# The first-pixel load moved behind store 0, load 10 behind store 1, and two halves fewer stored in thirds

## Chip, core, metric

The kernel runs on one NeuronCore of a Trainium2 chip. The metric is the device time of one execution in microseconds; lower is better. The engines are PE (TensorE), DVE (VectorE), ACT (ScalarE), POOL (GpSimd) and SP (SyncE, which here only issues DMAs and waits).

## What is computed

The input `x` is (32, 128, 96, 96) in float32: 32 images of 128 channels. A group norm (32 groups of 4 channels) is followed by a small dynamic convolution, and the result is added to `x`:

```python
g = _gn(x)                                              # group norm, 4 channels a group
f = relu(conv1x1(g, w1, b1))                            # 128 -> 32 channels
pooled = g.reshape(N, C, 3, 32, 3, 32).max(axis=(3, 5)) # 3x3 block maxima
k = relu(conv1x1(pooled, w1, b1))
W_dyn = wk * k + bk                                     # a 3x3 depthwise kernel per image
y = depthwise_conv3x3(f, W_dyn, padding=1) + b_adap
out = x + conv1x1(y, w_fuse, b_fuse)                    # 32 -> 128 channels
```

Every byte of `x` is read once (151 MB) and every byte of the output written once (151 MB).

## The kernel before

**Halves and slots.** Each image is cut into two halves of 48 rows, so that there are `STEPS` = 64 halves. The channels are the 128 partitions, and a half is 128 x 4608 float32, 2304 KB. `x_sb` holds five images, which is ten slots of a half (`SLOTS` = 10). A half is loaded into its slot, all statistics, maxima and convolutions read it there, the result is added into it in place, and it is stored from there. Half h + 10 can be loaded only when the store of half h has landed.

**The steps.** The compute engines run a loop over steps t. In step t half t goes through the first convolution and the depthwise stage, half t - 1 through the last convolution (`conv_c`, three groups) and the additions on DVE (`add`, three groups, L501), and half t + 3 (`AHEAD` = 3) through its maxima on DVE (`strip_maximum`, L462), sums on POOL (L307) and squares on ACT (L374). Each addition raises `c_added` by one.

**The queue of SP.** All loads and stores are issued by SP, in program order. First the strips of halves 0 and 1, the weights and the halves 2 to 8 in two parts each, then the load of `pixels`, then half 9, which waits for `totalled` (its slot serves as scratch before). Then comes a loop over h: `store(h)` waits for the three additions of half h, and a `load` waits until the slot's store has landed. Load 10 stands directly behind store 0. From store 2 on, load h + 9 stands behind store h: it waits for store h - 1, so one store is always issued after the one that the load waits for. The last `GROUPED` = 4 halves are stored in three groups each (128 x 4 x 384 float32, 768 KB), each group as soon as its addition is done.

**The first pixels.** The squares are taken around a reference value per channel group, made from the first pixel of each image. For the images below `REFS` = 3, PE averages the first pixel from the loaded half (`sum_ref`, L624); for all later ones it is done at once from `pixels`, a 128 x 32 tile gathered from DRAM by one DMA of single values of 4 bytes (L259 issues it, L621 reads it). `sum_ref(m)` is called in step t = 2(m - 2), so the pixels are first read in step 2, between the second and the third addition of half 1. DVE copies the result out in `take_ref`.

Of the kernel before, what the change touches and what calls it, by code (L numbers as in the profile page):

```python
# [19 lines left out]
STEPS = HALVES * N  # L20
HPIX = PIX // HALVES
HROWS = HGT // HALVES
SLOTS = NX * HALVES
# [16 lines left out]


GROUPS = 3
GROUPED = 4
GPIX = CPIX // GROUPS


# [8 lines left out]
EARLY = 4  # L55


REFS = 3

BOX = TAPS  # L60
KILL = -(2.0 ** 126)
# [5 lines left out]
def conv_kernel(nc, x_d, w1_d, vec_d, wf_d, const_d, tapsel_d, out_d):  # L67
# [4 lines left out]
    with ctx:  # L72
        def sb(name, shape, dt=f32):
            return ctx.enter_context(nc.sbuf_tensor(name, shape, dt))

        def sem(name):
            return ctx.enter_context(nc.semaphore(name))
# [30 lines left out]
        pixels = sb("pixels", [P, N])  # L108
# [24 lines left out]
        pixels_loaded = sem("pixels_loaded")  # L133
# [32 lines left out]
        def wait(eng, s, value):  # L166
            if value > 0:
                eng.wait_ge(s, value)


        def half(h):
            i, k = (h // HALVES) % NX, h % HALVES
            return x_sb[:, i, k * HPIX:(k + 1) * HPIX]
# [5 lines left out]
        def dram(ap, h):  # L179
            k = h % HALVES  # L180
            return ap[h // HALVES, :, k * HPIX:(k + 1) * HPIX]
# [5 lines left out]
        def in_parts(h):  # L187
            return h < SLOTS or h >= STEPS - PARTED
# [20 lines left out]
        def strip(h, j):  # L209
            return half(h)[:, j * SPIX:(j + 1) * SPIX]  # L210

        def group(h, g):
            return half(h).rearrange("p (q w) -> p q w", q=CHUNKS)[:, :, g * GPIX:(g + 1) * GPIX]
# [6 lines left out]
        def stored(h):  # L220
            return 16 * (h // SLOTS + (GROUPS if h >= STEPS - GROUPED else 1))

        block = ctx.enter_context(nc.Block())

        @block.sync
        def _(sp):
            def load(h):
                if h >= SLOTS:
                    sp.wait_ge(x_stored[h % SLOTS], stored(h - SLOTS))
                if in_parts(h):  # L230
                    sp.dma_start(half(h)[:, 0:UPPER * WID], dram(x_d, h)[:, 0:UPPER * WID]  # L231
                                 ).then_inc(x_loaded[h % SLOTS], 16)
                    sp.dma_start(half(h)[:, UPPER * WID:HPIX], dram(x_d, h)[:, UPPER * WID:HPIX]  # L233
                                 ).then_inc(x_loaded_low[h % SLOTS], 16)
                else:
                    sp.dma_start(half(h), dram(x_d, h)).then_inc(x_loaded[h % SLOTS], 16)  # L236

            def store(h):
                sp.wait_ge(c_added, GROUPS * (h + 1))
                sp.dma_start(dram(out_d, h), half(h)).then_inc(x_stored[h % SLOTS], 16)  # L240

            def store_group(h, g):
                sp.wait_ge(c_added, GROUPS * h + g + 1)
                to = dram(out_d, h).rearrange("p (q w) -> p q w", q=CHUNKS)[:, :, g * GPIX:(g + 1) * GPIX]
                sp.dma_start(to, group(h, g)).then_inc(x_stored[h % SLOTS], 16)

            for h in range(HALVES):
                for j in range(3):
                    sp.dma_start(strip(h, j), dram(x_d, h)[:, j * SPIX:(j + 1) * SPIX]
                                 ).then_inc(x_first[3 * h + j], 16)  # L250
            sp.dma_start(vec_sb[:], vec_d).then_inc(w_loaded, 16)
            sp.dma_start(wf_sb[:], wf_d).then_inc(w_loaded, 16)
            sp.dma_start(w1_sb[:], w1_d).then_inc(w_loaded, 16)
            sp.dma_start(const_sb[:, SEL:NCONST], const_d[:, SEL:NCONST]).then_inc(w_loaded, 16)
            sp.dma_start(tapsel[:], tapsel_d).then_inc(w_loaded, 16)
            for h in range(HALVES, SLOTS - 1):
                load(h)
            with nc.allow_non_contiguous_dma(reason="the first pixel of each image"):
                sp.dma_start(pixels[:], x_d.rearrange("n p w -> p n w")[:, :, 0]).then_inc(pixels_loaded, 16)  # L259
            sp.wait_ge(totalled, HALVES)  # L260
            load(SLOTS - 1)

            for h in range(STEPS - GROUPED):
                store(h)
                if h == 0:
                    load(SLOTS)
                elif 1 < h and h - 1 + SLOTS < STEPS:
                    load(h - 1 + SLOTS)
            for h in range(STEPS - GROUPED, STEPS):
                for g in range(GROUPS):  # L270
                    store_group(h, g)
            for h in range(STEPS - SLOTS, STEPS):
                sp.wait_ge(x_stored[h % SLOTS], stored(h))
# [88 lines left out]
        def _(act):  # L362
# [4 lines left out]
            def square(h, j):  # L367
                m, p = h // HALVES, SQUARES * (h % HALVES) + j
                here(act, h, HROWS // SQUARES * j, HROWS // SQUARES * (j + 1))
                if p == 0:  # L370
                    act.wait_ge(ref_ready, min(m, REFS) + 1)
                    wait(act, stat_summed, m - 1)
# [64 lines left out]
        def _(dve):  # L437
# [33 lines left out]
            def take_ref(m):  # L471
                dve.wait_ge(ref_summed, m + 1)
                end = N if m == REFS else m + 1
                nc.vector.tensor_copy(ref[:, m:end], ref_ps[:, m:end]).then_inc(ref_ready, 1)
# [7 lines left out]
            def take_gates(n):  # L482
                dve.wait_ge(gates_summed, n + 1)
                nc.vector.scalar_tensor_tensor(fbias[:], gate_of(n)[:, TAPS:TAPS + 1], -1.0, b1, ALU.mult,
                                               ALU.add).then_inc(fbias_ready, 1)
                dve.wait_ge(fbias_ready, n + 1)
                g = gate_of(n)[0:CM, 0:TAPS].rearrange("p (q k) -> p q k", q=1).to_broadcast([CM, CHUNKS, TAPS])
                at = tapsel[:, :].rearrange("p (q k) -> p q k", q=CHUNKS)[:, :, 0:TAPS]
                nc.vector.tensor_scalar(at, g, fbias[0:CM, :], 0.0, ALU.add, ALU.max  # L489
                                        ).then_inc(tapsel_ready, 1)  # L490
# [32 lines left out]
            for t in range(STEPS + 1):  # L523
# [21 lines left out]
                if k == 1 and 1 < n + 1 < N:  # L545
                    take_gates(n + 1)
                if k == 0 and n + 2 <= REFS:
                    take_ref(n + 2)
# [8 lines left out]
        def _(pe):  # L557
# [60 lines left out]
            def sum_ref(m):  # L618
                if m == REFS:
                    pe.wait_ge(pixels_loaded, 16)  # L620
                    nc.tensor.matmul(ref_ps, avg4, pixels[:], start=True, stop=True).then_inc(ref_summed, 1)  # L621
                else:
                    here(pe, HALVES * m, 0, 1)
                    nc.tensor.matmul(ref_ps[:, m:m + 1], avg4, x_sb[:, m % NX, 0:1], start=True, stop=True  # L624
                                     ).then_inc(ref_summed, 1)
# [10 lines left out]
            def sum_gates(n):  # L636
                pe.wait_ge(fold_ready, n + 1)
                pe.wait_ge(pooled_ready, n + 1)
                nc.tensor.matmul(gate_of(n), w1_fold[:, n % 2, :], pooled[:, n % 2, 0:TAPS + 1], start=True,  # L639
                                 stop=True).then_inc(gates_summed, 1)  # L640
# [22 lines left out]
            for t in range(STEPS + 1):  # L663
# [8 lines left out]
                if k == 0 and n < N:  # L672
                    pe.wait_ge(tapsel_ready, n + 1)
                if k == 1 and n + 2 <= REFS:
                    pe.wait_ge(ref_ready, n + 3)
# [20 lines left out]
                if k == 1 and 1 < n + 1 < N:  # L696
                    sum_gates(n + 1)
                if k == 0 and n + 2 <= REFS:
                    sum_ref(n + 2)
# [58 lines left out]
```

## Time and profile before

| | |
|---|---|
| time of the runs, median (lowest to highest) | 739.31 us (738.78 to 740.6), 3 runs |
| the profiled execution, its own time | 738.8 us |
| its span from first to last instruction | 736.9 us |
| mean granted TensorE clock over the span | 0.988 |
| bytes moved by DMA | 303.53 MB, mean 412 GB/s |
| busy: DVE, PE, ACT, POOL | 93%, 86%, 78%, 78% |

The profile covers one execution. The span leaves out 1.9 us that the time of that execution holds. The digits of a line of slices are tenths of a slice of 18.4 us. The DMA share is the mean over the 16 DMA engines of the core: a share of 0.07 is about one engine of sixteen.

### The profile page before, as it was taken

What the parts mean: (1) busy time and instruction counts of PE and PEld (TensorE: products, weight loads), DVE (VectorE), ACT (ScalarE), POOL (GpSimd) and SP (SyncE); (2) the same over time, 40 slices, a digit from 0 to 9 for tenths busy, and PEclk for the clock granted to TensorE, in tenths of its full rate; (3) what the DMA queues carried; (4) which work ended last, traced back from release to release, by engine and by line L of the source; (5) the groups of instructions that cost most, each with busy time, mean ns of one, the idle gap of its engine ahead of it and who ended that gap; (6) DMA issues with size and microseconds to landing.
All of it is one profiled execution on the core that took longest, in us unless ns stands there. A gap on an engine that the chain in (4) does not pass through costs nothing.

```text
span 736.9 us, 14302 instructions
## 1 busy us (share of the span) xinstructions
PE 630.1 (86%) x5738; PEld 260.6 (35%) x5738; DVE 683.8 (93%) x554; ACT 573.9 (78%) x702; POOL 574.0 (78%) x421
## 2 busy tenths in 40 slices
PE   1897989899999988998999898888888888989991
PEld 0333333333433333333333333333333333333330
DVE  6797999999999999999999999999999999999863
ACT  6776988888889888888888787887787877888630
POOL 6887889888888898888888887777977778897500
PEclk9998999999999999999999999999999999999997
DMA  9997999999999999999999999999999999999987
GB/s 357 423 404 261 380 422 427 425 427 429 427 428 428 429 429 428 430 430 429 430 430 430 426 425 429 424 425 426 425 417 427 426 419 406 423 417 424 427 336 270
DMA packets 31346, 303.53 MB, mean 412 GB/s; under 512 B 6768, under 2 KB 13232, under 8 KB 14128
## 3 DMA queue, kind: packets, MB, share of 16 engines
q1 hardware_dynamic: 31136, 302.48, 98.3%
q8 instruction: 46, 0.75, 0.4%
q14 instruction: 20, 0.16, 0.1%
q10 hardware_dynamic: 144, 0.13, 0.1%
HBM read 151.60 MB, written 150.99 MB: 411 GB/s over the span
## 4 chain that ended last, share of the span: by engine, by line
DVE 40%; DMA 39%; issue 9%; PE 4%; SPq 4%; POOL 1%; ACT 0%; DVEq 0%; POOLq 0%; ACTq 0%
DMA x_out<-x_sb 33%; DVE x_sb L501 21%; DVE strip_max L462 17%; DMA pixels<-x_in 4%; DMA x_sb<-x_in 2%; SPq L231 2%; SPq L233 1%; PE c_ps L613 1%; PE ab_ps L573 1%; POOL sums L307 1%; PE ab_ps L590 1%; PE ab_ps L601 1%; DVE tapw L494 1%; DVE tapsel L489 1%; SPq L236 0%
## 5 line engine op out<-in xcount | busy, mean ns | idle before, releaser
L501 DVE SCALAR_TENSOR_TENSOR x_sb<-c_ps,zbias,x_sb 128x1536 f32<-128x1536 f32 x190 | 342.1, 1801 | 7.3 <-PE c_ps L613 7.3
L462 DVE TENSOR_REDUCE strip_max<-x_sb 128x3 f32<-128x1536 f32 x192 | 332.5, 1735 | 0.3 <-DMA x_sb<-x_in 0.3
L307 POOL TENSOR_TENSOR sums<-sums,x_sb 128x1152 f32<-128x1152 f32 x120 | 317.2, 2644 | 13.2 <-POOL sums L307 0.4
L374 ACT ACTIVATE squares<-x_sb,ref 128x2304 bf16<-128x2304 f32 x128 | 282.5, 2207 | 22.1 <-DMA x_sb<-x_in 20.3
L613 PE MATMUL c_ps<-fields,tapw 32*128 32x384 f32 x1520 | 182.5, 533 | 16.8 <-DVE x_sb L501 15.2
L307 POOL TENSOR_TENSOR sums<-x_sb 128x1152 f32<-128x1152 f32 x60 | 159.8, 2663 | 42.4 <-DMA x_sb<-x_in 42.4
L573 PE MATMUL ab_ps<-x_sb,w_fold 128*32 128x480 f32 (+2 forms) x1536 | 159.0, 540 | 15.3 <-ACT fields L410 13.4
L398 ACT ACTIVATE f_sb<-ab_ps,fbias 128x480 f32<-128x480 f32 (+1 forms) x192 | 118.3, 633 | 63.2 <-PE ab_ps L573 58.6
L590 PE MATMUL ab_ps<-f_sb,stw 128*32 128x392 f32 x1152 | 139.4, 497 | 4.1 <-ACT f_sb L398 4.1
L601 PE MATMUL ab_ps<-s_sb,const_sb 32*128 32x384 f32 x1152 | 136.5, 485 | 5.7 <-ACT s_sb L405 5.6
L613 PEld LDWEIGHTS c_ps<-fields,tapw 32*128 32x128 f32 x1520 | 65.0, 184 | 84.6 <-DVE x_sb L501 82.8
L601 PEld LDWEIGHTS ab_ps<-s_sb,const_sb 32*128 32x128 f32 x1152 | 73.7, 184 | 59.4 <-ACT s_sb L405 18.8
L573 PEld LDWEIGHTS ab_ps<-x_sb,w_fold 128*32 128x32 f32 x1536 | 54.9, 110 | 99.5 <-issue 61.1
L410 ACT ACTIVATE fields<-ab_ps 128x1152 f32<-128x1152 f32 x64 | 71.8, 1121 | 17.1 <-PE ab_ps L601 15.6
L389 ACT ACTIVATE sums<-sums 128x1152 f32<-128x1152 f32 x60 | 69.3, 1155 | 18.2 <-POOL sums L307 18.0
L590 PEld LDWEIGHTS ab_ps<-f_sb,stw 128*32 128x32 f32 x1152 | 41.3, 109 | 92.8 <-issue 54.3
L405 ACT ACTIVATE s_sb<-ab_ps 96x392 f32<-96x392 f32 x64 | 31.3, 489 | 22.2 <-PE ab_ps L590 22.0
L329 POOL TENSOR_TENSOR sm<-pooled,ref 128x1 f32<-128x1 f32 x32 | 6.1, 191 | 41.2 <-DVE pooled L478 41.1
L639 PE MATMUL c_ps<-pooled,w_fold 128*128 128x10 f32 x62 | 12.0, 267 | 16.1 <-DVE x_sb L501 15.1
L287 POOL TENSOR_TENSOR x_sb<-x_sb 128x1152 f32<-128x1152 f32 x8 | 20.9, 2643 | 6.0 <-DMA x_sb<-x_in 6.0
L374 ACT ACTIVATION_READ_ACCUMULATOR squares<-x_sb,ref 128x1 f32 x128 | 24.2, 189 | 0.0
L644 PE MATMUL c_ps<-wf_sb,tapsel 32*128 32x128 f32 x64 | 15.0, 315 | 10.0 <-DVE x_sb L501 10.0
(54 smaller groups left out, 222.8 us busy)
## 6 DMA issues: line engine op xcount, KB each, us to landing
x_out<-x_sb SPq DMA_DIRECT2D x60, 2304.0 KB, 22.0
x_sb<-x_in SPq DMA_DIRECT2D x50, 2304.0 KB, 16.7
x_sb<-x_in SPq DMA_DIRECT2D x24, 1152.0 KB, 18.0
x_out<-x_sb SPq DMA_DIRECT2D x12, 768.0 KB, 10.9
x_sb<-x_in SPq DMA_DIRECT2D x6, 768.0 KB, 8.4
const_sb<-const_in SPq DMA_DIRECT2D x1, 352.5 KB, 10.6
const_sb<-const_in ACTq DMA_DIRECT2D x1, 128.0 KB, 5.0
w_sb<-w_in SPq DMA_DIRECT2D x1, 64.0 KB, 10.8
```

Source lines behind the costliest of these rows:

```text
L307: nc.gpsimd.tensor_tensor(to, quarter(h, 0) if j == 1 else to, quarter(h, j), ALU.add).then_inc(summed, 1)
L374: nc.scalar.activation(squares[:], half(h)[:, j * QPIX:(j + 1) * QPIX], ACT.Square, bias=ref[:, m:m + 1], scale=-1.0, accum_out=stats_of(m ...
L389: nc.scalar.activation(part, part, ACT.Copy, accum_out=stats_of(h // HALVES)[:, h % HALVES:h % HALVES + 1]).then_inc(totalled, 1)
L398: nc.scalar.activation(f_sb[:, r:r + rows, 1:1 + WID], ab_ps[:, u, 0:rows * WID].rearrange("p (r w) -> p r w", w=WID), ACT.Relu, bias=fbia ...
L405: nc.scalar.activation(s_sb[rows], ab_ps[rows, 3, 0:SW].rearrange("p (r w) -> p r w", w=FW), ACT.Copy).then_inc(st_ready, 1)
L410: nc.scalar.activation(fields[t % 2][:].rearrange("p (c w) -> p c w", c=PIECES), ab_ps[:, 0:PIECES, 0:TPIX], ACT.Copy).then_inc(fields_rea ...
L462: nc.vector.tensor_reduce(strip_max[:, p, :], blocks, AX.XY, ALU.max).then_inc(maxed, 1)
L501: nc.vector.scalar_tensor_tensor(part, c_banks(h, g)[:, :, 0:GPIX], zbias[:], part, ALU.add, ALU.add).then_inc(c_added, 1)
L573: last = nc.tensor.matmul(out[:, at:end], w1_fold[:, n % 2, 0:CM], x_sb[:, n % NX, lo * WID:hi * WID], start=True, stop=True)
L590: last = nc.tensor.matmul(ab_ps[32 * c:32 * c + 32, 3, 0:SW].rearrange("p (r w) -> p r w", w=FW), stw[:, kh, :], f_sb[:, at:at + PROWS, :] ...
L601: last = nc.tensor.matmul(ab_ps[:, c, 0:TPIX].rearrange("p (r w) -> p r w", w=WID), sel[rows, kw, :], s_sb[rows, :, kw:kw + WID], start=(k ...
L613: last = nc.tensor.matmul(to[:, q, 0:GPIX], tapw[rows, :], fields[h % 2][rows, g * GPIX:(g + 1) * GPIX], start=True, stop=True)
```

## The change

`load_pixels` is a function now and is called behind `store(0)`, where load 10 stood. Load 10 moves behind `store(1)`, which had no load behind it, so that the rule of the later loads holds for it too. `REFS` becomes 4: images 0 to 3 take their reference from the loaded half, and the pixels are first read in step 4. `GROUPED` becomes 2: halves 60 and 61 are stored whole, 62 and 63 in thirds.

```diff
-GROUPED = 4
+GROUPED = 2
@@
-REFS = 3
+REFS = 4
@@
+            def load_pixels():
+                with nc.allow_non_contiguous_dma(reason="the first pixel of each image"):
+                    sp.dma_start(pixels[:], x_d.rearrange("n p w -> p n w")[:, :, 0]).then_inc(pixels_loaded, 16)
+
@@
             for h in range(HALVES, SLOTS - 1):
                 load(h)
-            with nc.allow_non_contiguous_dma(reason="the first pixel of each image"):
-                sp.dma_start(pixels[:], x_d.rearrange("n p w -> p n w")[:, :, 0]).then_inc(pixels_loaded, 16)
             sp.wait_ge(totalled, HALVES)
             load(SLOTS - 1)
 
             for h in range(STEPS - GROUPED):
                 store(h)
                 if h == 0:
-                    load(SLOTS)
-                elif 1 < h and h - 1 + SLOTS < STEPS:
+                    load_pixels()
+                elif h - 1 + SLOTS < STEPS:
                     load(h - 1 + SLOTS)
```

On SP, the start of its list before: the last loads of halves 7 and 8, the pixels, half 9 (L231 and L233), and then whole stores (L240) and whole loads (L236), beginning with store 0 and load 10.

```order
L233 DMA x_sb<-x_in 128x2304
L231 DMA x_sb<-x_in 128x2304
L233 DMA x_sb<-x_in 128x2304
L259 DMA pixels<-x_in 128x32x1
L231 DMA x_sb<-x_in 128x2304
L233 DMA x_sb<-x_in 128x2304
L240 DMA x_out<-x_sb 128x4608
L236 DMA x_sb<-x_in 128x4608
L240 DMA x_out<-x_sb 128x4608 x2
L236 DMA x_sb<-x_in 128x4608
```

The same place in the changed kernel, where the pixels' load is at L249:

```order
L231 DMA x_sb<-x_in 128x2304
L233 DMA x_sb<-x_in 128x2304
L240 DMA x_out<-x_sb 128x4608
L249 DMA pixels<-x_in 128x32x1
L240 DMA x_out<-x_sb 128x4608
L236 DMA x_sb<-x_in 128x4608
L240 DMA x_out<-x_sb 128x4608
L236 DMA x_sb<-x_in 128x4608
```

Half 9 now directly follows half 8, the pixels stand between stores 0 and 1, and load 10 has store 1 in front of it; from store 2 on the order is the same.

On PE, the end of step 2 before: the depthwise stage of half 2 (L601), the pixels' product, the product for the taps of image 1 (L644), the last group of `conv_c` of half 1 (L613), and then the first convolution of half 3 (L573).

```order
L601 MATMUL ab_ps<-s_sb,const_sb 128x384 x8
L621 MATMUL c_ps<-pixels,const_sb 128x32 [waits pixels_loaded,c_added]
L644 MATMUL c_ps<-wf_sb,tapsel 128x128 [waits tapsel_ready]
L613 MATMUL c_ps<-fields,tapw 128x384 x4
L573 MATMUL ab_ps<-x_sb,w_fold 32x480 [waits fold_ready,fields_ready]
```

The same place in the changed kernel (all lines of PE are two higher), where the product reads the first pixel of half 6 in its slot:

```order
L603 MATMUL ab_ps<-s_sb,const_sb 128x384 x8
L626 MATMUL c_ps<-x_sb,const_sb 128x1 [waits x_loaded6,c_added]
L646 MATMUL c_ps<-wf_sb,tapsel 128x128 [waits tapsel_ready]
L615 MATMUL c_ps<-fields,tapw 128x384 x4
L575 MATMUL ab_ps<-x_sb,w_fold 32x480 [waits fold_ready,fields_ready]
```

The wait for the pixels is gone from step 2; the product that has it stands at the end of step 4, at the same place of that step.

## Rows read from the trace of the kernel before

**Rows 1.** The page: busy time by engine, the DMA share by slice, stores by size.

```profile
PE 630.1 (86%) x5738; PEld 260.6 (35%) x5738; DVE 683.8 (93%) x554; ACT 573.9 (78%) x702; POOL 574.0 (78%) x421
...
DMA  9997999999999999999999999999999999999987
...
x_out<-x_sb SPq DMA_DIRECT2D x60, 2304.0 KB, 22.0
```

**Rows 2.** Waits of SP: us in total, times, longest us.

```profile
SPq L236 <- DMA x_out<-x_sb: 511.7, 50, 14.8
...
SPq L240 <- DVE x_sb L501: 25.2, 9, 10.4
```

**Rows 3.** Two long windows: us; busy us of each engine; granted clock, DMA share, GB/s.

```profile
100.00:280.00 180.00, 164.34 (x1522) 68.85 (x1521) 179.40 (x146) 154.40 (x190) 153.03 (x113) 1.00 1.01 428
300.00:600.00 300.00, 264.69 (x2441) 109.40 (x2438) 291.33 (x235) 245.10 (x301) 248.64 (x178) 1.00 1.01 426
```

**Rows 4.** The same view around the pixels' load and the first stores.

```profile
54.00:58.00 4.00, 1.13 (x12) 0.38 (x6) 3.08 (x2) 3.22 (x4) 3.71 (x3) 0.88 0.75 64
58.00:71.00 13.00, 12.27 (x92) 5.17 (x92) 8.72 (x9) 8.03 (x10) 8.25 (x10) 0.78 0.97 364
71.00:74.00 3.00, 2.52 (x31) 1.25 (x32) 2.96 (x5) 1.26 (x3) 2.86 (x2) 1.00 0.03 5
74.00:82.00 8.00, 7.09 (x68) 2.69 (x60) 8.00 (x6) 7.59 (x9) 7.71 (x4) 1.00 0.99 329
```

**Rows 5.** The chain that ended last, three of its pieces: start us, us, what.

```profile
28.21 30.39 DMA pixels<-x_in
...
667.36 14.02 DMA x_sb<-x_in
...
717.60 5.27 DVE x_sb L501 x3
```

**Rows 6.** Timeline of SP, 39 to 74 us: start us, us, what.

```profile
39.68 17.83 SPq L231 DMA_DIRECT2D x_sb<-x_in  x1
57.56 0.43 SPq L233 DMA_DIRECT2D x_sb<-x_in  x1
58.04 0.43 SPq L240 DMA_DIRECT2D x_out<-x_sb  x1
73.31 0.33 SPq L236 DMA_DIRECT2D x_sb<-x_in  x1
```

**Rows 7.** Timeline of the compute engines, 46 to 83 us: start, us, what, [idle before].

```profile
46.49 1.81 DVE L501 SCALAR_TENSOR_TENSOR x_sb<-c_ps,zbias,x_sb 128x1536 f32<-128x1536 f32 x1
...
55.35 1.73 DVE L462 TENSOR_REDUCE strip_max<-x_sb 128x3 f32<-128x1536 f32 x1
...
58.73 0.60 PE L621 MATMUL c_ps<-pixels,const_sb 128*128 128x32 f32 x2 [3.61 <-DMA pixels<-x_in]
...
59.80 1.16 ACT L389 ACTIVATE sums<-sums 128x1152 f32<-128x1152 f32 x1 [2.58 <-POOL sums L307]
...
61.73 1.81 DVE L501 SCALAR_TENSOR_TENSOR x_sb<-c_ps,zbias,x_sb 128x1536 f32<-128x1536 f32 x1
...
82.05 0.37 PE L644 MATMUL c_ps<-wf_sb,tapsel 32*128 32x128 f32 x1 [0.53 <-DVE x_sb L501]
```

**Rows 8.** Timeline at the end: the store of half 59, and half 61.

```profile
690.59 0.33 SPq L240 DMA_DIRECT2D x_out<-x_sb  x1
...
708.55 1.81 DVE L501 SCALAR_TENSOR_TENSOR x_sb<-c_ps,zbias,x_sb 128x1536 f32<-128x1536 f32 x1
```

**Rows 9.** Output tile, stores issued from 690 to 691: only that of half 59.

```profile
DMA to landing us min/median/max: 22.4/22.4/22.4
```

**Rows 10.** Windows of the end, with the columns of rows 3.

```profile
709.00:713.00 4.00, 4.00 (x45) 1.41 (x40) 2.59 (x2) 1.90 (x3) 0.00 (x0) 1.00 0.44 167
713.00:732.00 19.00, 7.32 (x67) 2.76 (x61) 9.40 (x6) 1.62 (x2) 0.00 (x0) 0.84 1.01 361
733.00:736.00 3.00, 0.00 (x0) 0.00 (x0) 0.00 (x0) 0.00 (x0) 0.00 (x0) 0.50 0.07 25
```

## The prediction

> **What bounds the kernel now.** I read the page first, then SP's waits, then windows, and last the timelines of the two places that the change touches. The page gives DVE as the busiest engine, at 93%, and beside it a DMA line that is 9 in every slice but the fourth (7) and the last two [rows 1]. Two resources near their limit: the question is which of them the end hangs on. SP waits 511.7 us for stores to land, 50 times, before it may issue a load, and only 25.2 us for DVE's additions [rows 2]. So the slots turn round at the pace of the transfers. The long windows show how this came about: from 100 to 280 us DVE is busy for 179.40 of 180 us, from 300 to 600 us for 291.33 of 300 [rows 3]. Early on DVE works off loads that lie ready; later it has caught up and idles 8.7 us in 300. The transfers meanwhile run at 428 and 426 GB/s with a share of 1.01, that is full. A program whose transfers are full and whose compute has caught up ends earlier by what the transfers gain, if compute can follow. At the end the chain goes through the last load, issued at 667.36 and landed 14.02 us later, and through the last additions, 717.60 to 722.87 [rows 5].
>
> The transfers are not full in one place, 54 to 82 us. At 427 GB/s as the full rate, the windows give what is lost [rows 4]: 54 to 58 us, 64 GB/s, 4 x (427 - 64) / 427 = 3.4 us; 58 to 71 us, 364 GB/s, 1.9 us; 71 to 74 us, 5 GB/s, 3.0 us; 74 to 82 us, 329 GB/s, 1.8 us. Together 10.1 us. The first is the pixels' load itself: 128 x 32 = 4096 values of 4 bytes, which occupy the DMA engines while nearly no bytes move; it landed at 28.21 + 30.39 = 58.6 us [rows 5]. The third is a true gap (share 0.03): store 0 was issued at 58.04, load 10 had to wait until it had landed, at 73.31, and no other transfer was behind store 0 in SP's order [rows 6]. The second and the fourth follow on those two: packets right after a restart move more slowly, with the share near 1.
>
> **Store 0 and load 10.** Store 0 could have gone when the third addition of half 0 was done, 46.49 + 1.81 = 48.3 us [rows 7]. It went at 58.04, since SP was held 17.83 us in issuing the first part of half 9, until 57.5, behind the pixels' load in the queue [rows 6]. After the change half 9 is issued at 39.68 and after with nothing small in front, store 0 at 48.3, and the pixels behind it. In the queue's own time: half 8's transfers end at about 54 us, where the pixels began; half 9 then takes 5.5 us (2304 KB, 2.36 MB, at 427 GB/s) [rows 1, 3], to 59.5; store 0 to 65; the pixels 3.4 us, to 68.5. SP is held again behind the pixels, now in issuing store 1, until about 68 to 69. Store 1's data (additions done before 61.73 + 1.81 = 63.5 even at the old pace [rows 7]) is ready. Load 10 needs store 0, which landed by about 67, so it is issued right behind store 1. The 3.0 us gap and the slow restart of 1.8 us behind it go: 4.8 us. The pixels' 3.4 us stay, only their place changes. The restart behind the pixels (1.9 us over 58 to 71) is the unknown: it stays whole if it belongs to the pixels, since SP is held there as before, and goes if it belonged to the loads that were started then. I take half, 0.9 us, as no row here separates the two; bounds 0 and 1.9. Sum for the transfers: 4.8 + 0.9 = 5.7 us, between 4.8 and 6.7.
>
> **The first-pixel product.** At step 2 PE waited 3.61 us for the pixels and DVE with it: its maxima ended at 55.35 + 1.73 = 57.1, its addition began at 61.73 [rows 7]. Without the wait the addition starts at about 57.1, 4.6 us earlier. What is late next is POOL: ACT's sum at 59.80 waits for it [rows 7] and stands ahead of the activations of step 3, so that a part of the 4.6 us is given back there; I count 3.5 us for DVE. REFS = 4 adds one small product on PE and one copy on DVE (the neighbours take 0.4 to 0.6 and 0.2 us), under the slack below. The new wait for the pixels is ahead of the row at 82.05 [rows 7], by then about 78.5; the pixels should have landed by about 71, so 7 us of cover. If the cover is gone, PE stands, and behind it the last addition of half 3 and then store 3.
>
> Can compute follow? The transfers move 5.7 us ahead, DVE only 3.5. DVE needs 2.2 us of its slack, and has 8.7 us from 300 to 600 us alone [rows 3]. It can. Store 3 and the next ones wait a little longer for DVE, but each has two transfers (11 us) queued in front of it, so no gap follows.
>
> **The end.** Store 59 was issued at 690.59 and landed 22.4 us later, at 713.0 [rows 8, 9]. In the last 3 us only one DMA engine of sixteen works (share 0.07, 25 GB/s) while from 713 to 732 all are full [rows 10]. A store has landed when its slowest share has, so the end belongs to one straggling engine: it is at work until 736 at least and the span ends at 736.9, so it takes 23.0 to 23.9 us for halves 60 to 63, or 5.75 to 5.97 each, with no gap. The fast engines do run dry, at 167 GB/s from 709 to 713, and move thirds at 361 GB/s against 427 [rows 10, 3], but they are done 4 us before the end. With halves 60 and 61 whole, the straggler takes between 5.5 (the full rate) and 5.97 us for each: a gain of 0 to 0.9 us. I take 0.1, since the nearest row, the straggler's own rate of 25 GB/s on one engine, is if anything above a sixteenth of the thirds' 361, so the thirds don't seem to slow it. The price would be a wait for the last addition of half 61, which ends at 710.4 [rows 8]: the straggler is at half 60 until at least 718.5, so it never sees this. The fast engines do, and then need 5.5 us for half 61 and six thirds at 2.2 us, to about 731, still ahead of the straggler.
>
> The Trainium skill ("DMA: Bandwidth & Descriptors", Measured) gives 341 GB/s for 1 MB transfers and 425 for 16 MB, and advises at least 1 MiB. By it, the six thirds of 768 KB that become two whole stores (4.72 MB) would give at least 4.72/341 - 4.72/425, 13.8 - 11.1 = 2.7 us as an estimate. The rate of the rows, 361 against 427, has the same sign and a smaller size.
>
> **Sum.** 738.8 us, the profiled execution's own time, less 5.7 and 0.1 is 733.0. The median of the runs lies 0.5 us above that execution, so I give 733.5.
>
> **Rivals.** (1) The end pays too: if the straggler's lag is only what the thirds leave it with, the end follows the fast engines' rate, 4.72 x (1/361 - 1/427) = 2.0 us more: 731.5. For it: the thirds are visibly slower. Against it: the straggler lagged before, since store 59 already took 22.4 us. 1 in 10. (2) The restarts stay wherever they move (1.9 and 1.8 us) and only the gap of 3.0 goes: 739.3 - 3.1 = 736.2. For it: SP is still held behind the pixels and a large DMA starts after them. Against: there is one restart now where there were two. 1.5 in 10. (3) No change that can be told: the gap behind store 0 becomes one behind the pixels, because SP issues store 1 only when they are through; a gap of 3 us there, with its restart, leaves 738.5 or so. For it: before, SP came free only 1 us ahead of the pixels' landing. Against: that was enough to lose little (share 0.75 over 54 to 58). 0.7 in 10. (4) Slower: the pixels come late for step 4. It decides from the point where they land after 78.5 and the delay outruns DVE's 6.5 us of slack, that is from 85 us; each us beyond is a us of the end, and landing at 93 would cost what the transfers gain and 2 to 3 us more: 742. In the trace they took 30.4 us from issue [rows 5]; from 48.8 that would be 79, which is 0.5 us late and no more. 0.5 in 10. The forecast itself, 732.3 to 735.0, has the rest, 6.3 in 10.
>
> **Numbers.** What a measurement of this kernel tells from no change is about 0.3%, 2.2 us. Rivals (1), (2) and the forecast lie beyond it on the fast side: 0.88 faster, 0.07 within, 0.05 slower. The range from 731.5 to 736.4 takes in rivals (1) and (2) and leaves out the last two and the edges.
>
> **What would show it.** After the change: store 0 issued near 48.3, store 1 near 69, load 10 right behind it near 70 instead of 73.31; no window with 5 GB/s near 71 to 74; one window of small packets near 65 to 69; DVE's first addition of half 2 near 62 to 63; no wait of PE on the pixels; later loads all about 5.7 us earlier, the last near 661.7. At the end, still one engine for 3 to 5 us. The prediction is wrong if the loads' lead shrinks between 100 and 600 us (then the straggler, not the queue, set the pace), or if a new wait of PE for the pixels appears near 78 us.

## The result and the profile after

| | before | after |
|---|---|---|
| median of the runs (lowest to highest), 6 runs each | 738.9 us (738.39 to 740.6) | 733.24 us (732.38 to 735.79) |
| ratio to before, 95% interval | | 0.9927 (0.9906 to 0.9947) |
| the profiled execution, its own time | 738.8 us | 733.77 us |
| its span | 736.9 us | 732.0 us |

The changed kernel is 0.73% faster, 5.4 us by the ratio; the forecast was 733.5 us. A second measurement of it, later and beside other kernels of this case, gave 0.9915 (0.9884 to 0.9946).

The page after shows the same picture but for the DMA line, where the 7 in the fourth slice has become a 9 and the last two slices read 96 instead of 87:

```profile
PE 631.2 (86%) x5740; PEld 260.9 (36%) x5740; DVE 683.4 (93%) x555; ACT 574.1 (78%) x702; POOL 573.7 (78%) x421
...
DMA  9999999999999999999999999999999999999996
```

It answers to [rows 1]. The engines do the same work in a shorter span. The timeline of SP after, the counterpart of [rows 6] (start us, us, what):

```profile
39.70 0.33 SPq L231 DMA_DIRECT2D x_sb<-x_in  x1
40.07 0.43 SPq L233 DMA_DIRECT2D x_sb<-x_in  x1
48.34 0.35 SPq L240 DMA_DIRECT2D x_out<-x_sb  x1
48.73 0.44 SPq L249 DMA_DIRECT2D pixels<-x_in  x1
59.12 9.31 SPq L240 DMA_DIRECT2D x_out<-x_sb  x1
68.48 0.43 SPq L236 DMA_DIRECT2D x_sb<-x_in  x1
```

The first part of half 9 is issued in 0.33 us instead of 17.83, store 0 goes at 48.34, the issue of store 1 is held for 9.31 us behind the pixels, and load 10 follows it at 68.48, where it went at 73.31 before. The windows, the counterpart of [rows 4] (us; busy us of each engine; granted clock, DMA share, GB/s):

```profile
54.00:65.00 11.00, 8.53 (x72) 3.42 (x69) 9.38 (x10) 8.26 (x11) 9.81 (x10) 0.91 1.03 434
65.00:68.00 3.00, 3.00 (x26) 1.06 (x23) 1.56 (x2) 1.33 (x2) 2.90 (x3) 0.76 1.09 77
68.00:71.00 3.00, 2.99 (x31) 1.47 (x29) 3.00 (x3) 2.49 (x3) 2.86 (x3) 1.00 0.78 295
71.00:74.00 3.00, 3.00 (x34) 0.91 (x26) 2.96 (x5) 2.11 (x4) 2.86 (x3) 1.00 1.24 455
74.00:82.00 8.00, 7.12 (x68) 3.23 (x68) 8.00 (x8) 7.75 (x9) 7.69 (x3) 1.00 0.94 327
```

The small packets now stand at 65 to 68 us (77 GB/s). The window with 5 GB/s is gone, 71 to 74 us moves 455. But 74 to 82 us still moves only 327 GB/s, as before (329). Against 427 GB/s, and by the same sum as in the prediction, 4.9 us are lost between 54 and 82 us (-0.2, 2.5, 0.9, -0.2 and 1.9), where it was 10.1. The chain at the end, the counterpart of [rows 5]:

```profile
662.98 14.03 DMA x_sb<-x_in
...
713.25 5.27 DVE x_sb L503 x3
```

The last load is issued at 662.98 instead of 667.36, 4.4 us earlier, and the program ends 69.0 us after it (732.0), where it was 69.5 (736.9). So 4.4 us come from ahead of the last load and 0.5 from behind it. Of the 5.2 us gained by 82 us, 0.8 do not arrive at the last load. DVE has less slack than before: SP's waits for its additions, the counterpart of the second line of [rows 2], are 93.9 us in 21 times instead of 25.2 in 9.

```profile
SPq L240 <- DVE x_sb L503: 93.9, 21, 15.3
```

### The profile page after: what moved, and what is told of

Its sections match the earlier page's. It is cut to its first block, busy times and chain, and to the rows that moved or that the text cites. A ratio compares the mean times of both kernels' runs of the same rounds, so it can differ in the third digit from the quotient of the medians.

```text
span 732.0 us, 14304 instructions
## 1 busy us (share of the span) xinstructions
PE 631.2 (86%) x5740; PEld 260.9 (36%) x5740; DVE 683.4 (93%) x555; ACT 574.1 (78%) x702; POOL 573.7 (78%) x421
## 4 chain that ended last, share of the span: by engine, by line
DVE 45%; DMA 31%; issue 11%; POOL 5%; PE 5%; SPq 1%; ACT 1%; DVEq 0%; POOLq 0%; ACTq 0%
DMA x_out<-x_sb 27%; DVE x_sb L503 23%; DVE strip_max L464 20%; POOL sums L309 3%; DMA x_sb<-x_in 2%; DMA tapsel<-tapsel_in 1%; POOL x_sb L289 1%; PE ab_ps L592 1%; PE c_ps L615 1%; PE ab_ps L603 1%; DVE tapw L496 1%; DVE tapsel L491 1%; PE ab_ps L575 1%; PE ab_ps L583 0%; ACT f_sb L400 0%
## 5 line engine op out<-in xcount | busy, mean ns | idle before, releaser
L400 ACT ACTIVATE f_sb<-ab_ps,fbias 128x480 f32<-128x480 f32 (+1 forms) x192 | 118.6, 633 | 60.0 <-PE ab_ps L575 55.2
L592 PE MATMUL ab_ps<-f_sb,stw 128*32 128x392 f32 x1152 | 141.1, 502 | 3.6 <-ACT f_sb L400 3.4
L391 ACT ACTIVATE sums<-sums 128x1152 f32<-128x1152 f32 x60 | 69.3, 1155 | 15.1 <-POOL sums L309 14.9
L592 PEld LDWEIGHTS ab_ps<-f_sb,stw 128*32 128x32 f32 x1152 | 41.6, 110 | 93.0 <-issue 55.1
L407 ACT ACTIVATE s_sb<-ab_ps 96x392 f32<-96x392 f32 x64 | 31.4, 490 | 25.2 <-PE ab_ps L592 25.0
## 6 DMA issues: line engine op xcount, KB each, us to landing
w_sb<-w_in SPq DMA_DIRECT2D x1, 64.0 KB, 10.7
```

The source lines that it names most:

```text
L391: nc.scalar.activation(part, part, ACT.Copy, accum_out=stats_of(h // HALVES)[:, h % HALVES:h % HALVES + 1]).then_inc(totalled, 1)
L400: nc.scalar.activation(f_sb[:, r:r + rows, 1:1 + WID], ab_ps[:, u, 0:rows * WID].rearrange("p (r w) -> p r w", w=WID), ACT.Relu, bias=fbia ...
L407: nc.scalar.activation(s_sb[rows], ab_ps[rows, 3, 0:SW].rearrange("p (r w) -> p r w", w=FW), ACT.Copy).then_inc(st_ready, 1)
L592: last = nc.tensor.matmul(ab_ps[32 * c:32 * c + 32, 3, 0:SW].rearrange("p (r w) -> p r w", w=FW), stw[:, kh, :], f_sb[:, at:at + PROWS, :] ...
```

## The experiments

Two theories stood against each other, with the tail as a third question. **Theory 1:** the transfers set the end, and an edit is worth the time that it takes out of the hole of 54 to 82 us. **Theory 2:** the early start of the compute engines, which no longer wait for the pixels in step 2, is what pays. All kernels in one table. "Lost" is the time that the transfers lose from 54 to 90 us against 427 GB/s, that is 36 x (427 - GB/s) / 427 from a window of each trace; the next columns are when the last load is issued and how long after it the span ends. The ratio is over many runs, the traces are one execution each. Each ratio compares a kernel with before on the same chip; it is not the quotient of the two medians and differs from it by up to 0.3% (b_cheap: 736.17 / 738.63 is 0.9967, the ratio 0.9942), so differences are taken from the ratio and its interval. "b" kernels are before with one edit, "a" kernels after with one.

| kernel | ratio to before (95%) | lost, us | last load issued | from there to the end |
|---|---|---|---|---|
| before | 1 | 10.0 | 667.36 | 69.5 |
| b_refs4 | 0.9993 (0.9969 to 1.0017) | 9.9 | 667.12 | 69.6 |
| b_load10 | 0.9962 (0.9932 to 0.9992) | 4.6 | 664.83 | 69.6 |
| b_grouped2 | 0.9974 (0.9952 to 0.9995) | 9.8 | 668.73 | 69.0 |
| b_cheap | 0.9942 (0.9914 to 0.9969) | 4.3 | 665.94 | 69.6 |
| after | 0.9927 (0.9906 to 0.9947) | 4.8 | 662.98 | 69.0 |
| after_again | 0.9915 (0.9884 to 0.9946) | 4.6 | 662.24 | 69.0 |
| a_load10 | 0.9918 (0.9895 to 0.9942) | 5.0 | 663.38 | 69.0 |
| a_grouped4 | 0.9917 (0.9886 to 0.9947) | 4.9 | 663.03 | 69.6 |
| a_grouped0 | 0.9897 (0.9862 to 0.9932) | 4.9 | 661.28 | 68.2 |
| a_pix2 | 0.9966 (0.9943 to 0.9988) | 7.8 | 664.19 | 69.0 |
| a_refs3 | 1.0003 (0.9982 to 1.0024) | 10.0 | 670.59 | 69.3 |
| a_cheap | 0.9878 (0.9843 to 0.9914) | 0.0 | 659.56 | 69.0 |
| a_cheap_g0 | 0.9834 (0.9804 to 0.9865) | 0.0 | 656.62 | 68.3 |

**Which part of the change pays?**

b_refs4:

```diff
-REFS = 3
+REFS = 4
```

> Before with REFS = 4 alone: PE no longer waits for the pixels in step 2, but the pixels stay ahead of half 9 in SP's list, and load 10 directly behind store 0. Theory 1 (the transfers set the end; an edit is worth the time it takes out of the hole of 54 to 82 us): store 0 is still issued at 58 and the gap at 71 to 74 stays, so no change beyond 0.5 us, 738.4 to 739.4. Theory 2 (the early start of the compute engines is what the change brings): DVE starts half 2 some 3.5 us earlier and the end follows, 735 to 736.

No change: 739.45 us median, 0.9993. Its trace has DVE early and the transfers not: the first addition of half 2 starts at 62.61, 3.7 us earlier than in before (66.31), while store 0 is still issued at 57.95 and the hole is whole:

```profile
66.31 1.81 DVE L501 SCALAR_TENSOR_TENSOR x_sb<-c_ps,zbias,x_sb 128x1536 f32<-128x1536 f32 x1
62.61 1.81 DVE L501 SCALAR_TENSOR_TENSOR x_sb<-c_ps,zbias,x_sb 128x1536 f32<-128x1536 f32 x1
```

```profile
54.00:90.00 36.00, 31.66 (x294) 13.66 (x288) 34.31 (x30) 30.07 (x37) 31.40 (x26) 1.00 0.89 309
```

The first line is of before, the other two of b_refs4. That is against theory 2: an early start alone is worth nothing that can be measured, with an interval of 1.8 us to either side.

b_load10:

```diff
-                if h == 0:
-                    load(SLOTS)
-                elif 1 < h and h - 1 + SLOTS < STEPS:
+                if 0 < h and h - 1 + SLOTS < STEPS:
                     load(h - 1 + SLOTS)
```

> Before with load 10 moved behind store 1 alone, the pixels where they were, REFS = 3. Theory 1: store 1 is in the queue when store 0 lands, so the gap of 3.0 us goes, perhaps the slow 1.8 us behind it too: 734.1 to 735.9. Theory 2: PE still waits for the pixels at 58.7 us, so no change, 738.4 to 739.4.

738.13 us median beside a before of 740.57, ratio 0.9962: 2.8 us less, 0.6 to 5.0. Faster, as theory 1 has it and theory 2 has not, but less than the 3.0 to 4.8 us that were expected at its middle. The place itself did what was expected, and more:

```profile
58.00:71.00 13.00, 12.46 (x92) 5.16 (x92) 8.84 (x9) 8.05 (x10) 8.41 (x10) 0.78 0.98 380
71.00:74.00 3.00, 2.57 (x28) 1.36 (x32) 2.96 (x5) 1.38 (x2) 2.86 (x2) 1.00 1.01 433
74.00:82.00 8.00, 7.04 (x72) 2.66 (x60) 8.00 (x6) 7.59 (x11) 7.71 (x4) 1.00 1.01 426
```

The gap and the slow packets behind it are both gone. The gain of 5.4 us at 90 us has shrunk to 2.5 us at the last load. Where it went in this execution can be seen later in the trace (columns as above; the first two lines are of b_load10, the third of before):

```profile
300.00:400.00 100.00, 90.79 (x839) 38.17 (x836) 99.69 (x80) 84.82 (x104) 87.19 (x62) 1.00 1.00 427
...
500.00:600.00 100.00, 85.67 (x773) 34.91 (x768) 92.80 (x74) 77.96 (x97) 80.08 (x55) 0.98 1.01 408
...
500.00:600.00 100.00, 85.80 (x794) 34.81 (x786) 95.19 (x76) 79.82 (x99) 82.07 (x57) 1.00 1.01 422
```

From 500 to 600 us it moves 408 GB/s at a full share, where before has 422. So packets are slower there, without a gap. The loads show when the lead over before was lost: load 46 went at 470.92 instead of 475.70, still 4.8 us ahead, and load 55 at 574.90 instead of 576.68, 1.8 us ahead.

b_cheap, in which the pixels' load reads contiguous values, at its old place:

```diff
-                sp.dma_start(pixels[:], x_d.rearrange("n p w -> p n w")[:, :, 0]).then_inc(pixels_loaded, 16)
+                sp.dma_start(pixels[:], x_d[0, :, 0:N]).then_inc(pixels_loaded, 16)
```

> Before with the cheap load of the pixels (32 consecutive values per channel of image 0; only the value around which the squares are taken differs), everything else in its place, load 10 directly behind store 0 again. Theory A (two separate losses: the pixels with the slow packets behind them, and a gap from load 10 waiting for store 0 with nothing queued): store 0 goes at 48 us, lands at about 67, and the transfers stand for about 3 us there; of the 10.1 us lost between 54 and 82 us 3 to 4 stay: 732 to 734, and a window with nearly no bytes at 65 to 68 us. Theory B (the gap came from the pixels' holding SP up): it goes as well, nothing is lost, 729 to 730.5.

736.17 us beside 738.63, ratio 0.9942, 4.3 us less (2.3 to 6.4). The median is above the 732 to 734 of theory A. Its ten executions fall into four of 733.1 to 734.4 us and six of 735.6 to 738.6, and the profiled one, 737.29, is of the second kind. The place in the queue goes by theory A: 4.3 us stay lost, and SP shows why. Store 0 goes at 48.26, load 10 waits for it until 67.58 with nothing behind:

```profile
48.26 0.35 SPq L240 DMA_DIRECT2D x_out<-x_sb  x1
67.58 0.33 SPq L236 DMA_DIRECT2D x_sb<-x_in  x1
67.95 4.85 SPq L240 DMA_DIRECT2D x_out<-x_sb  x2
```

```profile
54.00:58.00 4.00, 2.30 (x23) 1.53 (x18) 3.00 (x2) 3.16 (x3) 3.71 (x3) 0.87 1.02 416
58.00:71.00 13.00, 12.52 (x112) 4.83 (x109) 11.49 (x13) 9.06 (x11) 10.92 (x11) 0.91 0.81 325
71.00:74.00 3.00, 2.92 (x30) 0.85 (x25) 3.00 (x2) 2.84 (x4) 3.00 (x2) 1.00 1.16 393
74.00:82.00 8.00, 7.02 (x67) 2.93 (x65) 8.00 (x7) 7.62 (x11) 7.71 (x4) 1.00 0.94 380
```

The share of 0.81 over 13 us is 2.5 us without transfers, most of it at 65 to 68 us, where the share is 0.24. At 74 to 82 us there are slow packets again, 380 GB/s, and within that stretch and just ahead of it, at 73 to 76 us, 264 GB/s at a share of 0.94, though this kernel has no gather of single values in its queue. So the gap is a loss of its own. And slow packets follow a stretch in which no large transfers moved, whether the engines stood in it (here, and in before at 71 to 74 us) or worked on small values (after, at 65 to 68 us, share 1.09).

a_load10, which puts load 10 ahead of store 1 in the changed kernel:

```diff
                 if h == 0:
                     load_pixels()
-                elif h - 1 + SLOTS < STEPS:
+                    load(SLOTS)
+                elif 1 < h and h - 1 + SLOTS < STEPS:
                     load(h - 1 + SLOTS)
```

> After, but load 10 stands directly behind the pixels and ahead of store 1. Theory 1: what matters is that something is queued while store 0's landing is awaited, and the pixels are that; store 0 lands at about 68, load 10 and store 1 go one behind the other at 68 to 69, so the same as after within 0.7 us, 732.6 to 733.9. Rival (a store has to be in front of each load): the gap returns, about 3 us more than after, 736.

734.52 us, ratio 0.9918, the same as after within what can be told (0.9927 and 0.9915), and 5.0 us lost against 4.8. With the pixels behind store 0, load 10's place no longer matters: the pixels are what is queued while the landing is awaited. So the two moves of the change do not add up. Either fills the gap. (With the pixels in their old place, b_load10, load 10's move does it.)

**What do the pixels cost?** a_cheap (b_cheap's edit, made in the changed kernel's `load_pixels`) and a_pix2 (a second load into an unread tile, behind the first):

```diff
+                    sp.dma_start(pixels_2[:], x_d.rearrange("n p w -> p n w")[:, :, 0]).then_inc(pixels_twice, 16)
```

> After, with the pixels' load at the same place but reading 32 consecutive values of each channel of image 0 (128 rows of 128 bytes in place of 4096 values of 4 bytes). Only the value around which the squares are taken differs, the rest of the computation is the same. Theory 1: the 2.5 to 3.4 us of the small packets go, and part of the slow packets of 73 to 81 us (1.9 us) if they belong to the pixels: 3 to 5.5 us less than after, 728 to 730.5. Rival (DVE has no slack left for it): less than 1 us.

> After, with the pixels loaded twice, the second time into a tile that nobody reads. Theory 1: the small packets take another 2.5 to 3.4 us of the transfers' time, so 735.7 to 737 (after is 733.2). Rival (the transfers have slack there): no change.

a_cheap took 730.49 us, ratio 0.9878, and nothing is lost any more:

```profile
54.00:58.00 4.00, 3.30 (x35) 1.42 (x36) 4.00 (x5) 2.25 (x3) 3.86 (x2) 1.00 1.03 428
58.00:71.00 13.00, 10.98 (x108) 4.70 (x104) 11.32 (x12) 10.52 (x14) 11.86 (x12) 1.00 1.02 428
71.00:74.00 3.00, 2.68 (x26) 0.64 (x18) 3.00 (x3) 2.67 (x4) 2.86 (x2) 1.00 1.02 436
74.00:82.00 8.00, 7.44 (x74) 3.76 (x74) 8.00 (x7) 7.70 (x12) 6.76 (x3) 1.00 1.01 431
```

The small packets and the slow ones of 74 to 82 us went together, 4.8 us. At the last load it is 3.4 us less than after, in the ratio 3.6 us, so that here too a part of the 4.8 does not arrive. a_pix2 lost 3.0 us more than after at the place, its last load came 1.2 us later and its ratio is 0.9966, or 2.9 us more than after. So a load of these 4096 small values costs 2.5 to 3 us in packets and, where it stops the large transfers, some 2 us in slow packets behind it.

a_refs3, in which PE needs the pixels in step 2 although they stand behind store 0:

```diff
-REFS = 4
+REFS = 3
```

> After with REFS = 3: the pixels are behind store 0, landing at about 69.7 us, but PE needs them in step 2, about 56 us. PE and DVE stand for 13 us there, so DVE's additions come about 12 us later than in after (half 2's first at 74 to 75 in place of 62.6) and store 1 with them. Theory 1: store 1 can go at 74 or so, the queue runs dry for 3 to 6 us behind the pixels, and DVE, with 11 us of slack over the program, loses about 12: 736 to 741. Theory 2: the end moves by the whole 12 us, 745.

739.09 us beside 737.99, ratio 1.0003: the whole gain is gone and no more. PE waited 14.8 us for the pixels (the row: engine, line, waited for, us in total, times, longest), store 1 came at 74.16, and the transfers stood:

```profile
PE c_ps L623 <- DMA pixels<-x_in: 14.8, 1, 14.8
```

```profile
71.00:74.00 3.00, 3.00 (x17) 0.59 (x16) 1.98 (x3) 0.18 (x1) 0.00 (x0) 0.50 0.00 0
```

The gap has moved, with the 10.0 us lost of before. DVE's delay of 11 us (first addition of half 2 at 77.18 instead of 66.31) was taken up by its slack, since the time is that of before. (The profiled execution, at 741.72 us, was the slowest of its twelve, the others took 738.27 to 739.67, so its last load at 670.59 is probably later than theirs.) REFS = 4, worth nothing alone, is what the move of the pixels needs.

**The end.** b_grouped2 (the first edit below, on before), a_grouped4 (the second, on after) and a_grouped0 (the third, on after, where no half is stored in thirds):

```diff
-GROUPED = 4
+GROUPED = 2
@@
-GROUPED = 2
+GROUPED = 4
@@
-GROUPED = 2
+GROUPED = 0
```

> Before with GROUPED = 2 alone. Theory 1 with the straggler at the end: 0 to 0.5 us less, 738.4 to 738.9. Rival (the end goes by the rate of all sixteen engines, 361 GB/s in thirds against 427 whole): 2.0 us less, 736.9. A third possibility, that holding half 61 until its last addition costs: 1 to 3 us more.

> After with GROUPED = 4, as before had it. Theory 1 with the straggler: 0.1 to 0.6 us more than after, 733.3 to 733.9. Rival (all sixteen engines' rate sets the end): 2.0 us more, 735.2.

> After with GROUPED = 0: no half is stored in thirds. Straggler theory: the slowest DMA engine has a backlog of about a half (5.7 us) when the last addition ends, so that waiting for whole halves costs it nothing; the last load's issue is 68.5 to 69.1 us before the end (69.0 in after, 69.55 in before), time 732.5 to 733.3. Rival (the end needs the thirds to start early): 2 to 4 us more, 735 to 737.

The times can't tell it: b_grouped2 is 0.9974 (0.9952 to 0.9995), a_grouped4 0.9917 against after's 0.9927 and 0.9915, a_grouped0 0.9897 (0.9862 to 0.9932). The stretch from the last load to the end can, since it repeats within 0.1 us: 69.5 to 69.6 in the five traces with GROUPED = 4, 69.0 in six of the seven with 2 (69.3 in a_refs3), 68.2 and 68.3 in the two with 0. So two halves less in thirds are worth 0.5 us, and two more 0.7 to 0.8. The landings of whole stores of after, those of halves 60 and 61 (each row is one store, issued at 696.77 and 706.0):

```profile
DMA to landing us min/median/max: 17.5/17.5/17.5
```

```profile
DMA to landing us min/median/max: 13.9/13.9/13.9
```

They landed at 714.3 and 719.9, so the straggler took 5.6 us for half 61, and 11.6 us from there to about 731.5 for halves 62 and 63 in thirds, 5.8 each. In a_grouped0 the last two stores, issued at 713.4 and 718.5, landed 10.2 and 10.5 us later:

```profile
DMA to landing us min/median/max: 10.2/10.2/10.2
```

```profile
DMA to landing us min/median/max: 10.5/10.5/10.5
```

At 723.6 and 729.0, 5.4 us apart. The straggler moves a half in thirds in 5.8 to 5.9 us and whole in 5.4 to 5.6. In a_grouped0 it is still one engine that works last:

```profile
726.00:728.50 2.50, 0.00 (x0) 0.00 (x0) 0.00 (x0) 0.00 (x0) 0.00 (x0) 0.50 0.05 22
```

The rival that the end needs the thirds to start early (2 to 4 us more) is refuted, and so is the one that it goes by the rate of all sixteen engines (2.0 us for two halves). Both readings rest on the stretch behind the last load of each trace; the ratios only do not contradict them.

**The best version.** after_again is the changed kernel once more; a_cheap_g0 has the contiguous pixels' load and GROUPED = 0.

> The changed kernel itself, on the same chip as the next three, so that they can be set against it: 0.9927 of before, 0.990 to 0.995. In its trace the last load's issue comes 69.0 us before the end.

> After with the cheap load of the pixels and GROUPED = 0 together. If both effects are as in their own runs and add up: 730 or a little less, 8.5 to 9.5 us less than before. If the end needs the thirds: 732 to 734.

728.09 us beside 738.63 for before, ratio 0.9834 (0.9804 to 0.9865). That is 12.3 us less than before by the ratio and 10.5 by the medians, either way more than the expected 8.5 to 9.5. Its trace has the last load 10.7 us earlier than before and the stretch behind it 1.3 us shorter: the 10.0 us of the hole, the end, and 0.7 us in between. It beats both kernels. It is more than a new order, though: from image 4 on, the squares are taken around a value read from image 0 instead of the image's own first pixel. What that does where the images lie at very different levels, no run here shows.

## Why the prediction held, and where it did not

The mechanism was right and the size near it, though two terms were mis-sized in opposite ways: the transfers brought 4.4 us at the last load where 5.7 were added up, the end 0.5 where 0.1 was. Between the two traces that makes 4.9 us of span instead of 5.8, and the profiled execution of after took 733.77 us where the sum gives 733.0. That the median, 733.24 us, lies only 0.3 from the forecast of 733.5 is luck in part: the 0.5 us added for the median was the offset of three runs before, and the six runs after have their median 0.5 us below the profiled execution. The transfers set the end: it moves with what is lost at 54 to 90 us (b_refs4, b_load10, a_cheap) and not with DVE's start (b_refs4). Point by point:

- **Store 0, store 1, load 10.** Forecast at 48.3, 68 to 69 and near 70; measured 48.34, 59.12 held until 68.4, and 68.48. SP was held behind the pixels a second time, as worked out.
- **The gap of 3.0 us** went. The prediction gave it to load 10 having nothing behind store 0, and b_cheap, which brings it back without the small packets, shows that.
- **The slow packets.** Here a step failed: "The 3.0 us gap and the slow restart of 1.8 us behind it go". The gap went, but 74 to 82 us lost 1.9 us in after as in before. The rest came out 1.4 us better than counted, which hid most of it: the pixels' window lost 2.5 us and not 3.4, and the stretch behind them, 68 to 71 us, 0.9, about the half of the unknown restart that was counted as staying (1.9 - 0.9 = 1.0), while the windows on either side moved a little more than 427 GB/s (-0.2 each). The total lost was 4.9 us where 4.4 were forecast. What the runs show in place of that step: slow packets come behind a stretch without large transfers also where it ends just once, and not only right at the restart. In before, behind the gap that ended at 73.31, they come at 74 to 76 us and again at 78 to 82, with the full rate between:

  ```profile
74.00:76.00 2.00, 1.92 (x24) 0.55 (x16) 2.00 (x2) 1.92 (x4) 2.00 (x2) 1.00 0.99 276
76.00:78.00 2.00, 2.00 (x22) 0.64 (x18) 2.00 (x2) 2.00 (x2) 1.86 (x2) 1.00 1.01 433
78.00:82.00 4.00, 3.18 (x29) 1.50 (x26) 4.00 (x4) 3.67 (x5) 3.86 (x2) 1.00 0.97 304
```

  Before had two such stretches, after has one, and what follows it lies at 68 to 71 and at 74 to 82 us.
- **What arrives at the end.** 5.2 us at 82 us became 4.4 at the last load. The prediction counted one to one. Its own sign of being wrong, a lead of the loads that shrinks between 100 and 600 us, did not appear in after: load 13 went 5.4 us earlier than before, load 55 5.0 (571.70 instead of 576.68), the last 4.4. It did appear in b_load10 (4.8 us at load 46, 1.8 at load 55) and b_cheap (5.5 at load 46, 2.7 at load 55, 1.4 at the last), and there it was slower packets at full share: 408 and 405 GB/s from 500 to 600 us, against 423 in after. So this part of the lead went without any gap.
- **DVE's start.** Forecast 62 to 63, measured 62.63. The forecast of 3.5 us earlier held for this addition, but the next came only 2.2 us earlier (67.54 against 69.69). In this execution the granted clock of PE was at 0.50 from 63 to 66 us, the lower of its two levels (1.2 and 2.4 GHz), after PE had been busy for 2.23 of the 4 us before, and the depthwise stage took 3.87 us where after_again, the same kernel at a clock of 1.00 there, took 2.18:

```profile
62.74 3.87 PE L592 MATMUL ab_ps<-f_sb,stw 128*32 128x392 f32 x18 [0.26 <-ACT f_sb L400]
```

```profile
62.33 2.18 PE L592 MATMUL ab_ps<-f_sb,stw 128*32 128x392 f32 x18 [0.26 <-ACT f_sb L400]
```

  It cost nothing, as DVE's slack covered it.
- **The product in step 4** began at 79.91 and found the pixels landed; no wait of PE for them appears.
- **The end.** The term was sized 0.1 us and measured 0.5. The step that failed is "the thirds don't seem to slow it": it read the rate of the last engine when it worked alone, 25 GB/s [rows 10], instead of the landings of its stores. The bounds, 0 to 0.9 us, held it. The Trainium skill ("DMA: Bandwidth & Descriptors", Measured) has larger transfers at higher rates, for loads issued from GpSimd. The direction agrees with the runs. The estimate of 2.7 us made from its figures does not: the last landings follow one engine and not the mean of sixteen. Nor was "at least" right in it, since a store of 2304 KB lies between the two sizes and need not reach the rate of the larger.
- **What stays open.** Why large transfers slow down behind a stretch without them, and why some stretches from 450 us on are slower, was not found. Nor was it settled why b_load10 and b_cheap, which lose as little at 54 to 90 us as after, were timed 1.1 to 3.5 us slower than the two measurements of after. Of that, 0.5 us is the end, as both have GROUPED = 4; the intervals overlap in part, and from 500 to 600 us the traces show 408 and 405 GB/s against 423 and 418. A rival remains in a weaker form: DVE's early start might be worth something once the gap is closed. Before with load 10 moved and REFS = 4 together was not run. Against it stands b_cheap, in which the first addition of half 2 starts at 63.51 us, 2.8 us earlier than in before, and whose lead was lost all the same.

## What to carry over

Where loads wait for a buffer's store, keep another transfer queued behind the store that is waited for, and look for the one place, often the first of the series, where this is not so. A gather of thousands of small values cost the queue what its packets take in both places where it stood, and nearly as much again in the large transfers that restart behind it; ask first whether the values can be had contiguously, or need not be those. A start of the compute engines some us earlier was worth nothing by itself while the transfers set the end (b_refs4), but it was what allowed a transfer to be moved (a_refs3). And a gain early in the queue need not reach the end in full: follow the issue times of the loads through the trace.

## What the runs showed of the hardware

- 4096 values of 4 bytes in one DMA cost the transfers 3.4 us (before, 64 GB/s over 54 to 58 us) and 2.5 us (after, 77 GB/s over 65 to 68), and held up SP, at the next DMA that it issued, for 17.83 and 9.31 us.
- Behind a stretch in which no large transfers moved, they ran at 327 to 380 GB/s over 74 to 82 us at a share of 0.94 to 0.99 (before, after, b_cheap). Where there was no such stretch just before, it was 426 to 431 (b_load10, whose small values were through by 58 us, and a_cheap).
- At the end of the program the work of one DMA engine of sixteen goes on alone: share 0.07 and 25 GB/s from 733 to 736 us in before, 0.05 and 22 from 726 to 728.5 in a_grouped0.
- In a full queue the last halves landed 5.8 us apart when stored in thirds of 768 KB, and 5.4 to 5.6 us apart when stored whole (after, a_grouped0).
